# Issuing the two rows of maxima from ScalarE's queue instead of SyncE's

## The diff under test

Both DMAs of a batch's rows are issued in ScalarE's stream. ScalarE waits for the low part, which is written after the high one, and issues both rows. In the turns this stands one head behind ScalarE's write of the high part; for batch 0 it stands behind the copies of `queries_keys(4, 1)`. The data, the sizes and the semaphores that count the landings are the same.

```diff
--- before.py
+++ after.py
@@ -299,15 +299,6 @@
-            def write_rows(n):
-                s = n % STACKS
-                sp.wait_ge(high_ready, n + 1)
-                sp.dma_start(stack[STACK:STACK + 1, s, 0, :, :].rearrange("r h s -> r (h s)"),
-                             nmax_high[:, n % 2, :]).then_inc(rows_loaded[s], 16)
-                sp.wait_ge(low_ready, n + 1)
-                sp.dma_start(stack[STACK + 1:ROWS, s, 0, :, :].rearrange("r h s -> r (h s)"),
-                             nmax_low[:, n % 2, :]).then_inc(rows_loaded[s], 16)
-
@@ -331,14 +322,11 @@
             read_stack(2)
-            write_rows(0)
             write_parts(3)
             load_tokens(4)
             read_stack(3)
             write_parts(4)
             for i in range(0, B + 1):
-                if i + 1 < B:
-                    write_rows(i + 1)
                 read_stack(i + STACKS - 1)
                 store(i - 1)
                 write_parts(i + LEAD_PROJ)
@@ -628,6 +616,13 @@
+            def write_rows(n):
+
+                act.wait_ge(low_ready, n + 1)
+                for part, row in ((nmax_high, STACK), (nmax_low, STACK + 1)):
+                    act.dma_start(stack[row:row + 1, n % STACKS, 0, :, :].rearrange("r h s -> r (h s)"),
+                                  part[:, n % 2, :]).then_inc(rows_loaded[n % STACKS], 16)
@@ -669,6 +664,7 @@
             queries_keys(4, 0)
             maxima(0)
             queries_keys(4, 1)
+            write_rows(0)
             mixed_biases()
             tokens(5)
             for i in range(0, B + 1):
@@ -676,6 +672,8 @@
                     exponential(i, u)
                     if u == 5:
                         tokens(i + LEAD_PROJ + 1)
+                    for n in last_scored(i * H + u - 2):
+                        write_rows(n)
                     for n in last_scored(i * H + u - 1):
                         maxima(n)
```

## What the kernel has to compute

```python
q = (xn @ Wq + bq).reshape(B, S, H, dk).transpose(0, 2, 1, 3)
k = (xn @ Wk + bk).reshape(B, S, H, dk).transpose(0, 2, 1, 3)
v = (xn @ Wv + bv).reshape(B, S, H, D).transpose(0, 2, 1, 3)
scores = jnp.einsum('bhsd,bhtd->bhst', q, k) / jnp.sqrt(jnp.asarray(dk, x.dtype))
p = jax.nn.softmax(scores, axis=-1)
att = jnp.einsum('bhst,bhtd->bhsd', p, v)
out = att.reshape(S, B, D, H).sum(axis=-1).reshape(B, S, D)
```

## Baseline

| | before |
|---|---|
| median of 3 runs | 168.32 us (166.48 to 168.85) |
| profiled execution, its own time | 168.38 us |
| its span in the profile | 166.6 us |
| granted TensorE clock, mean | 0.976 |
| PE busy | 147.6 us (89%) |
| DVE busy | 124.7 us (75%) |
| ACT busy | 118.6 us (71%) |
| POOL busy | 109.8 us (66%) |
| DMA of the low row in the chain that ended last | 7% |

### One profiled run, no edit

The page is one execution under the profiler, slowest core; times in us unless marked ns, Lnnn a source line. Parts: engine busy times, 40 slices in busy tenths (PEclk is TensorE's granted clock), DMA queues, the critical chain, the costliest instruction groups (busy, mean ns, idle before and its releaser), DMA issues.

```text
span 166.6 us, 3845 instructions
## 1 busy us (share of the span) xinstructions
PE 147.6 (89%) x1263; PEld 93.9 (56%) x1263; DVE 124.7 (75%) x300; ACT 118.6 (71%) x311; POOL 109.8 (66%) x172
## 2 busy tenths in 40 slices
PE   4677898868869999979999999999999999999981
PEld 1424785634547566745666666676765656564640
DVE  2669168688849686988688888796969798987444
ACT  3343732759779999949597979797978667776980
POOL 7155893668877879988999896978838342240630
PEclk9956999999999999999999999999999999999998
DMA  2767499939958768686766868876785949201102
GB/s 63 219 209 210 120 224 223 185 90 274 192 134 191 160 156 163 159 168 152 147 172 131 190 124 193 156 165 138 181 176 147 199 122 193 67 1 32 35 2 63
DMA packets 28769, 24.68 MB, mean 148 GB/s; under 512 B 3580, under 2 KB 25348, under 8 KB 28750
## 3 DMA queue, kind: packets, MB, share of 16 engines
q1 hardware_dynamic: 27532, 24.30, 64.1%
q10 hardware_dynamic: 1186, 0.14, 0.5%
q0 software_dynamic: 32, 0.00, 0.0%
HBM read 15.87 MB, written 8.39 MB: 146 GB/s over the span
## 4 chain that ended last, share of the span: by engine, by line
PE 54%; DVE 15%; POOL 10%; DMA 9%; ACT 4%; issue 4%; ACTq 1%; SPq 0%; DVEq 0%; POOLq 0%
PE out_ps L1024 14%; PE max_ps L981 11%; DVE nmax L811 10%; PE exp_ps L1002 9%; DMA stack<-nmax_low 7%; PE qk_ps L1056 7%; PE vy_ps L1069 3%; DMA bqk_col<-in_L_attn_bk_dram 3%; PE exp_ps L952 2%; DVE att L862 2%; POOL z L381 2%; PE vy_ps L1056 2%; PE zt_ps L1035 1%; POOL parts L394 1%; POOL rest L390 1%
## 5 line engine op out<-in xcount | busy, mean ns | idle before, releaser
L811 DVE TENSOR_REDUCE nmax<-max_ps 128x2 f32<-128x512 f32 x128 | 81.8, 674 | 16.0 <-PE max_ps L981 16.0
L601 ACT ACTIVATE probs<-exp_ps 128x512 f32<-128x512 f32 x122 | 69.7, 595 | 18.7 <-PE exp_ps L1002 18.2
L981 PE MATMUL max_ps<-stack 96*128 96x256 bf16 x256 | 49.3, 275 | 4.9 <-DVE nmax L811 4.2
L1002 PE MATMUL exp_ps<-stack 98*128 98x256 bf16 x244 | 46.3, 272 | 1.9 <-DMA stack<-nmax_low 1.9
L981 PEld LDWEIGHTS max_ps<-stack 96*128 96x128 bf16 x256 | 19.4, 97 | 29.5 <-DVE nmax L811 12.0
L1024 PE MATMUL out_ps<-probs,values 128*32 128x256 f32 x496 | 33.2, 385 | 0.0
L390 POOL TENSOR_TENSOR rest<-qk,parts 128x512 f32<-128x512 f32 x15 | 17.3, 1157 | 17.1 <-ACT parts L623 17.1
L1002 PEld LDWEIGHTS exp_ps<-stack 98*128 98x128 bf16 x244 | 23.1, 98 | 7.6 <-DMA stack<-nmax_low 3.2
L399 POOL TENSOR_TENSOR normed<-att,rden 128x256 f32<-128x256 f32 x15 | 9.3, 619 | 21.2 <-DVE rden L869 21.2
L1024 PEld LDWEIGHTS out_ps<-probs,values 128*32 128x32 f32 x496 | 13.0, 109 | 11.8 <-issue 4.2
L381 POOL TENSOR_SCALAR z<-x_flat,mean_var,rstd 128x128 f32<-128x128 f32 x24 | 18.9, 793 | 0.1
(11 more groups left out here) (124 smaller groups left out, 161.7 us busy)
## 6 DMA issues: line engine op xcount, KB each, us to landing
parts_dram<-parts SPq DMA_DIRECT2D x15, 384.0 KB, 5.4
stack<-parts_dram SPq DMA_DIRECT2D x15, 384.0 KB, 4.7
stack<-parts_dram SPq DMA_DIRECT2D x15, 256.0 KB, 5.3
stack<-parts_dram SPq DMA_DIRECT2D x17, 128.0 KB, 5.7
out_dram<-result SPq DMA_DIRECT2D x15, 128.0 KB, 4.7
x_flat<-in_L_attn_x_dram SPq DMA_DIRECT2D x1, 768.0 KB, 6.5
x_flat<-in_L_attn_x_dram SPq DMA_DIRECT2D x1, 512.0 KB, 7.6
wv_sb<-in_L_attn_Wv_dram SPq DMA_DIRECT2D x1, 512.0 KB, 8.3
```

Source lines behind the costliest of these rows:

```text
L601: nc.scalar.activation(probs[:, u, :, :], shifted_bank(n * H + u)[:, :, :], ACT.Exp, scale=SCALE)\
L811: nc.vector.tensor_reduce(nmax[:, n % 2, u * TT:(u + 1) * TT], max_ps[u % 2][:, :, :], AX.X, ALU.max, negate=True).then_inc(max_done, 1)
L981: last = nc.tensor.matmul(max_ps[u % 2][:, t, :], stack[0:STACK, s, 0, u, t * P:(t + 1) * P], stack[0:STACK, s, 1, u, :], start=True, stop ...
L1002: last = nc.tensor.matmul(shifted_bank(m)[:, t, :], stack[:, s, 1, u, t * P:(t + 1) * P], stack[:, s, 0, u, :], start=True, stop=True)
```

## Measured

The kernel now needs 18.0% more time.

The changed kernel takes 198.87 us (median of 4 runs, 196.87 to 200.81), the kernel before 168.58 us in the same comparison: the ratio is 1.180, with a 95% interval of 1.173 to 1.187. It is slower by about 30 us, outside the range of the prediction.

A forecast was written before the change was run, and what follows sets the result against it. It took TensorE as busy almost without a gap mid-run, with ScalarE following head by head, and VectorE pacing the last four batches. 168.3 + 13 + 3 - 2 = 182, slightly less with shorter issues: 181 us, between 174 and 188.

The forecast's parts named there:

- the gain of 2 us: First batches: TensorE's 1.9 us of waits for the low row should end on a queue without large stack transfers ahead.
- The stall of TensorE at the product of head 6: Shifted product of head 6 waits for head 4's exponential: 1.2 us a batch, 13 us over about eleven batches.
- The last batches give some of it back: Last four batches: VectorE sets the pace and regains some of the stall, leaving some 3 us of loss.
- The rival that ScalarE isn't held by its issues: ScalarE's stream: issues hold nothing, low part needs no wait; about 166.5 us; chances 0.04 over 2% faster, 0.08 within 2%.
- the free time of ScalarE comes too late to take the stall up: ScalarE's idle time, 0.95 us before 105.85 us, comes later in the batch and cannot take up the stall.

## Afterwards

### Why the prediction was wrong

The direction was right: it forecast 181 us (174 to 188) and the kernel took 198.87. The step that failed is the gain of 2 us that it put on rows landing sooner from ScalarE's queue: they landed later, which cost some 10 us. The main cause of the slowdown is what the prediction named first: ScalarE waits for VectorE's low part and then makes two issues, with TensorE waiting for the exponential behind them. With SyncE holding its reads until the rows had landed, TensorE waited for them no longer than before (1.8 us against 1.9), this cost was what was left, and the kernel took 189.14 us, a ratio of 1.120 where the changed kernel had 1.180: about two thirds of the loss. The other third, some 10 us, is a term that the prediction had with the opposite sign.

- **The stall of TensorE at the product of head 6.** That product of shifted scores needs the buffer that ScalarE's exponential of head 4 frees, and this exponential stands behind the wait and the two issues. The prediction worked out 1.2 us a batch; a steady batch, one of the middle of the run, went from 7.95 to 9.36 us, 1.41 more. The mechanism was right. The two issues were taken as 1.0 us and occupied 1.16 (0.51 and 0.61, with a gap of 0.04), with 0.1 us more before the next activation: ScalarE stood 1.88 us instead of 0.20. So this term was sized too small, by 0.2 us a batch.
- **The last batches give some of it back.** They do not. The prediction put them at about 0.8 us each because VectorE sets the pace there. With SyncE holding its reads, those three batches went from 7.38 or 7.39 to about 8.8 us and the one behind them from 6.39 to 7.80, the full 1.4. Those that paid less were batches 0 to 2 (0.0, 0.7 and 0.95 us) and the two longest of the middle (9.32 and 8.78 us before), with 0.33 and 0.52 us. Over the whole run the stall makes 18.0 us of span (166.6 to 184.6), where the prediction had 16.
- **Two us of gain, because a queue without the large transfers ahead would end the waits for the low row.** This step failed. The waits of TensorE's products for that row rose from 1.9 to 8.5 us, and its median landing from 1.7 to 3.3 us, at most 5.4. In the first batches there were large transfers ahead of the rows on SyncE's queue, as the prediction has it, but ScalarE's queue does not lead past them. The row that TensorE waited for longest in the kernel before, issued at 42.67 us, landed at 47.47, just behind a write of parts (issued at 39.94, landed at 47.15); in the changed kernel the same batch's row, issued at 47.00 on ScalarE's queue, landed at 52.36, with the last of three reads that SyncE had issued from 45.81 to 46.64 (52.40). In the later batches SyncE, waiting for the maxima, had mostly kept the next stack's reads behind the rows. With the row issues gone from its stream it issues 768 KB of reads as soon as it may, and the rows of ScalarE's queue land with them: behind reads issued from 154.27 us on, the low row, issued at 155.68 us, landed after 5.4 us. When SyncE waited for the rows to land before it read, they landed in 1.7 and 1.8 us (medians) from ScalarE's queue, and the span fell by 10.4 us. By the Trainium skill ("DMA: Bandwidth & Descriptors", section "Issuing engines are not separate DMA queues") DMAs of different issuing engines run on the same 16 DMA engines and interleave; the landings here agree. By the Trainium skill (the same page, section "Queues, rings and completion order") the semaphore's write lands only after every earlier write of its DMA engine, across queues, which would hold a small DMA's completion until the reads' writes are through; that a row landed about when the reads did (161.03 us, the last read 160.71) fits, but no run here separates this from plain sharing.
- **The clock was not in the sum.** In the changed kernel the granted clock fell near the end of the long waits at the start: while TensorE waited for a row that landed 5.36 us after its issue, it was busy for 0.98 of 3.7 us, and then the clock was at 0.50, the 1.2 GHz level, from 51.7 to 58.5 us; in the batch before it was there from 38.0 to 41.4. Batches 0 and 1 lost 2.7 and 4.2 us for late row and slow clock together, which no run takes apart; with SyncE holding its reads the clock did not fall there, and they lost 0.0 and 0.7.
- **The rival that ScalarE isn't held by its issues.** The prediction gave it as the way to no loss, at about 166.5 us. With the rows left on SyncE's queue and two issues of the same size that wait for nothing added to ScalarE's stream, the kernel took 172.02 us (ratio 1.029): they run under the exponential ahead of them. With ScalarE's wait alone added it took 169.06 us (1.009). With both, and the rows still on SyncE's queue, it took 199.59 us (1.178). So the half that says "the issues cost little" is nearly true, and the wait turns it over: behind a wait that ends after the activation, the issues are added in full. That last kernel lost more than the stall alone (198.5 us of span against 184.6 with the rows issued by ScalarE and SyncE holding its reads): its pair of issues took 1.42 us instead of 1.16, and its clock fell more often. Its steady batches at full clock took 0.26 us more (9.62 against 9.36); over 13 batches that is an estimated 3.4 us, and most of the other 10 us lie in the batches with the clock at 0.50.
- **The place.** That the free time of ScalarE comes too late to take the stall up was right, and it is a matter of one head: with the wait and the issues behind the exponential of head 4, and SyncE holding its reads until the rows had landed, a steady batch took 7.96 us and the kernel 175.80 us.

### What to carry to other kernels

A queue is also an order: before a small, urgent DMA is taken off it, look at what large DMA stood behind it only because the queue waited, and will now be issued first. Another queue does not lead past large transfers that are already issued either: here the row landed with them whichever queue it was on. And an issue in a busy engine's stream is cheap while the engine still works on the instruction ahead of it; put a semaphore wait before it that ends later than that instruction, and wait, issue and everything behind them come one after another. The tests that told this apart were each half alone and both together: 1%, 3% and 18%.

### What the runs showed of the hardware

- An issue of a 4 KB DMA mostly occupied ScalarE's sequencer for 0.51 to 0.61 us, and started before the activation ahead of it did (issue at 101.91 us, activation at 102.00). Two issues in a row took about 1.16 us, also with an issue of SyncE overlapping them in most cases, 1.42 us in 13 batches in which SyncE issued within 0.02 us of the first, and once 1.81 us.
- A 4 KB DMA landed in 1.7 to 1.8 us on either queue in most cases in which no large transfer had been issued just ahead (2.5 and 3.3 us in two with nothing else under way), and in up to 5.4 us behind 768 KB of reads that another queue had issued. In the changed kernel such late rows landed within about 0.4 us of the last of the reads issued ahead of them: at 161.03 us behind reads landed at 160.71, at 52.36 beside 52.40.
- The granted clock of the changed kernel dropped to the 1.2 GHz level at 51.7 us, after TensorE had been busy for 0.98 of 3.7 us. In the kernel with the wait and the issues together, with gaps of 1.43 to 1.50 us ahead of one product in each batch, it fell repeatedly, to means of 0.909 to 0.943 over the runs, while with gaps of 1.23 us and SyncE holding its reads it stayed at full from 15.7 to 183.0 us of the profiled run (means of 0.950 to 0.987 over the runs); the kernel before had 0.965 to 0.990 in that comparison.
